# Two fused transformer layers on 8 cores: side work moved to other steps, modulation rows computed four at a time in column groups, and the last half of the tokens handed to the second layer in two pieces

## The chip, the cores and the metric

The kernel runs on the 8 cores of one Trainium2 chip, one program for all, each core with its own input. Cores 0 to 3 lie on one die, 4 to 7 on the other. The time of a run is that of the slowest core in device microseconds; lower is better. In the text PE is TensorE (matrix products), DVE is VectorE, ACT is ScalarE, POOL is GpSimd, and SP issues DMAs.

## The reference

Two layers, each with a modulated layer norm, an attention, a second modulated norm and a mixture of experts. Cut to what matters:

```python
def _layernorm(x, eps=1e-05):
    m, v = mean(x), var(x)
    return (x - m) / sqrt(v + eps)

# x: (2, 1024, 256); each layer l has its own c (2, 256) and wmod (256, 6 * 256)
mod = (silu(c) @ wmod).reshape(2, 6, 1, 256)
sa, ca, ga, sb, cb, gb = (mod[:, i] for i in range(6))
ga = (2 * (ga >= 0) - 1) * maximum(abs(ga), 0.25)        # gb alike
h = _layernorm(x) * (1 + ca) + sa
x = x + ga * attention(h)
h = _layernorm(x) * (1 + cb) + sb
x = x + gb * experts(h)
# layer 0: softmax attention, 16 heads, keys and queries of 16 latent and 16 rotary
#          columns, values of 16; 32 experts of width 96, the 8 best of each token
# layer 1: linear attention (elu + 1), output / (q . sum of keys);
#          8 experts of width 128, the 2 best, and a shared expert of width 512
```

## The kernel before

Each core takes 256 of the 2048 tokens as its own result, but computes layer 0 for all 1024 tokens of its batch, since layer 1's keys and values need them. The 1024 tokens are two halves (chunks) of 512, which are four tiles of 128. Each engine has its own instruction stream, written out in program order with explicit semaphores. The stages are these:

- Prologue: norm of x, latents, then `slots`. A slot is one use of a pair of PSUM banks; there are two pairs, so slot e waits until slot e-2 was emptied. Kinds: `project` (keys and queries of four heads; ACT copies the high halves, DVE takes the low ones), `values`, and `maximum` (two products, reduced by DVE to row maxima for the softmax). `AFTER` says which slots follow which maximum. `BESIDE` lists the maxima behind which one product of the modulation rows (`modulate_row`, `modulate_gate`) stands. ACT copies rows to `mod_row`; SP spreads them over the partitions; POOL limits the gates. The stretch ends with `max_transposes(0)` and `max_row(0)`, whose DMA the first scores wait for.
- Attention of layer 0: 64 steps of four scores, four exponentials (ACT) and four value products; `COUNTS` and two a step thereafter put the remaining slots into steps. `BESIDE_STEP` puts in the softmax denominators (`spread`) and the output projection of the first half. `RECIP0`, `STATS0`, `XHAT0`, `TR0`, `LOGITS0`, `EXP0` and `WT0` are step numbers of DVE's, PE's and ACT's part in the norm and routing of the first half. `root_begin` and `root_step` compute an inverse square root by iteration on DVE.
- Experts of layer 0: two chunks of 24 blocks `tau`. A block is a gate product (6 matmuls), an up product (6), and `down` of block tau-2 (12). `second_chunk(tau)` holds the second half's denominators, projection, norm and routing at the blocks `RECIP1`, `SPREAD1`, `OUT1`, `XHAT1`, `TR1`, `LOGITS1`, `EXP1`, `WT1`; `next_layer` does the first half's entry into layer 1. POOL splits expert weights into two halves of 16 bits meanwhile.
- Entry of the last half into layer 1: norm, transposes, keys and values, with `keep_clock` matmuls (results unused) between them. Then attention and experts of layer 1 for the core's own two tiles.

The two lines that set the step and block numbers before are:

```python
RECIP0, STATS0, XHAT0, TR0, LOGITS0, EXP0, WT0 = 35, 49, 52, 54, 56, 57, 61
RECIP1, SPREAD1, OUT1, XHAT1, TR1, LOGITS1, EXP1, WT1 = 1, 4, 6, 11, 13, 15, 16, 20
```

The lines of the trace that the text names most: L835 maximum, L799 project, L806 values slot, L815 modulation row, L874 `keep_clock`, L921 score, L935 value product, L941 spread, L784 transposes of the norm, L956 logits, L993 transposes of the routing, L1088 gate and up, L1161 down, L1042 keys and values (all PE); L1304 low halves, L1312 reduction of a maximum, L1250 and L1256 to L1258 the root, L1274 normalised x, L1439 last step of the routing weights (all DVE).

## Time and profile before

| | us |
|---|---|
| median of 3 runs (range) | 553.51 (551.13 to 556.36) |
| the profiled execution, its own time | 553.62 |
| its span, slowest core (core 5) | 551.7 |
| spans of the other cores | 539.2 to 548.1 |
| busy: PE, DVE, ACT, POOL | 504.2, 369.6, 263.5, 180.6 |

The time of an execution is about 1.9 us more than the span of its slowest core. Busy shares are averages over stages with different limits, so each stage has to be read by itself.

### The profile page before, as it was taken

The numbers are of one execution on the slowest core, as the hardware profiler recorded it, in microseconds if no ns is written. First come the engines' busy times: TensorE is split into PE (matmuls) and PEld (weight loads), VectorE is DVE, ScalarE is ACT, GpSimd is POOL, SyncE is SP. The second block draws the span as 40 slices with busy tenths as digits, with TensorE's granted clock in tenths as the row PEclk, the third lists the DMA queues.
The fourth block names the chain that finished last, engine by engine and source line by source line (L and its number), as shares of the span: only waits on it lengthen the run. The fifth ranks groups of instructions, "written<-read, shape, count | busy, mean of one in ns | idle before, by whom it ended". The sixth has DMA issues, their size and how long they took to land.

```text
span 551.7 us, 7899 instructions; the slowest of 8 cores (539.2 to 551.7 us)
## 1 busy us (share of the span) xinstructions
PE 504.2 (91%) x2902; PEld 230.5 (42%) x2902; DVE 369.6 (67%) x605; ACT 263.5 (48%) x485; POOL 180.6 (33%) x303
## 2 busy tenths in 40 slices
PE   8889988999999987788979998999999999978896
PEld 4322322222222222132335655665655565644574
DVE  4579787888889878934265576874765546575644
ACT  2523567777877766368521242423433163231531
POOL 4400982000000537619994099992000000020000
PEclk9779899999999999789988998999999999999898
DMA  5752640530000122303335134441212112000000
GB/s 154 216 132 46 160 112 1 122 129 1 11 5 8 26 105 67 115 1 95 125 120 167 59 114 137 132 139 62 92 58 76 40 58 68 29 29 1 1 1 21
DMA packets 19831, 41.85 MB, mean 76 GB/s; under 512 B 5118, under 2 KB 6878, under 8 KB 19564
## 3 DMA queue, kind: packets, MB, share of 16 engines
q1 hardware_dynamic: 15488, 23.58, 14.9%
q0 software_dynamic: 3568, 17.14, 9.9%
q10 hardware_dynamic: 736, 0.62, 0.5%
q8 instruction: 23, 0.38, 0.3%
q14 instruction: 16, 0.13, 0.1%
HBM read 33.42 MB, written 0.39 MB: 61 GB/s over the span
## 4 chain that ended last, share of the span: by engine, by line
PE 67%; DVE 20%; ACT 5%; issue 4%; DMA 2%; ACTq 1%; SPq 0%; DVEq 0%
PE psum L1088 22%; PE psum L1161 10%; PE psum L935 10%; PE psum L921 9%; DVE mpart L1312 6%; PE psum L835 4%; ACT shared L673 2%; PE psum L1042 2%; DVE arena L1274 2%; DVE arena L1304 2%; DVE st L1239 1%; PE psum L790 1%; DVE arena L1579 1%; PE psum L946 1%; DVE shared L1565 1%
## 5 line engine op out<-in xcount | busy, mean ns | idle before, releaser
L1312 DVE TENSOR_REDUCE mpart<-psum 128x2 f16<-128x1024 f32 x128 | 150.7, 1217 | 24.6 <-PE psum L835 23.5
L1088 PE MATMUL psum<-arena 128*128 128x512 f16 (+1 forms) x720 | 156.6, 364 | 1.5 <-issue 0.8
L673 ACT ACTIVATE shared<-psum 128x512 f32<-128x512 f32 x256 | 133.7, 604 | 50.5 <-PE psum L921 50.4
L1565 DVE TENSOR_TENSOR shared<-psum,shared 128x512 f32<-128x512 f32 (+1 forms) x56 | 36.5, 652 | 102.3 <-PE psum L1088 94.3
L1088 PEld LDWEIGHTS psum<-arena 128*128 128x128 f16 x720 | 71.2, 100 | 63.8 <-issue 4.5
L718 ACT ACTIVATE shared<-psum 128x512 f32<-128x512 f32 (+1 forms) x60 | 33.2, 554 | 133.0 <-PE psum L1088 128.5
L921 PE MATMUL psum<-arena 97*128 97x512 f16 x256 | 81.8, 399 | 9.0 <-ACT shared L673 8.0
L1161 PE MATMUL psum<-arena,shared 128*128 128x256 f16 x648 | 81.9, 275 | 1.5 <-DVE shared L1482 1.3
L513 POOL CAST arena<-stage 128x256 f16<-128x256 f32 x114 | 44.4, 436 | 117.0 <-PE psum L935 95.3
L517 POOL TENSOR_TENSOR arena<-stage,arena 128x256 f16<-128x256 f32 x114 | 81.6, 745 | 1.6
L1161 PEld LDWEIGHTS psum<-arena,shared 128*128 128x128 f16 x648 | 62.8, 99 | 21.4 <-DVE shared L1482 3.0
L935 PE MATMUL psum<-shared,arena 128*32 128x512 f32 x512 | 71.5, 632 | 0.1
L921 PEld LDWEIGHTS psum<-arena 97*128 97x128 f16 x256 | 20.3, 99 | 84.0 <-ACT shared L673 61.2
L835 PE MATMUL psum<-arena 32*128 32x512 f16 x256 | 40.3, 400 | 11.6 <-DVE mpart L1312 8.7
L1482 DVE TENSOR_TENSOR shared<-arena,shared 128x512 f16<-128x512 f32 (+1 forms) x60 | 45.9, 765 | 1.6 <-ACT shared L711 1.6
L711 ACT ACTIVATE shared<-arena 128x512 f16<-128x512 f32 (+1 forms) x60 | 34.9, 581 | 10.2 <-DVE arena L1579 10.0
L537 POOL TENSOR_TENSOR arena<-arena,gate 128x256 f32<-128x256 f32 x2 | 1.4, 728 | 113.1 <-DMA arena<-in_bo 113.1
L835 PEld LDWEIGHTS psum<-arena 32*128 32x128 f16 x256 | 10.3, 91 | 58.0 <-DVE mpart L1312 33.3
L1579 DVE TENSOR_TENSOR arena<-onehot,shared 128x512 f32<-128x512 f32 x43 | 33.7, 783 | 0.0
L874 PE MATMUL psum<-arena 128*128 128x512 f16 (+1 forms) x87 | 23.5, 422 | 1.4 <-DVE arena L1235 1.4
L503 POOL DMA_DIRECT2D stage<-in_w_moe x19 | 10.8, 568 | 34.0 <-DMA arena<-arena 29.0
L935 PEld LDWEIGHTS psum<-shared,arena 128*32 128x32 f32 x512 | 10.2, 110 | 16.3 <-issue 10.6
(188 smaller groups left out, 383.4 us busy)
## 6 DMA issues: line engine op xcount, KB each, us to landing
stage<-in_w_moe POOLq DMA_DIRECT2D x19, 768.0 KB, 4.7
arena<-arena SPq DMA_DIRECT2D x48, 128.0 KB, 2.3
onehot<-routing_d SPq DMA_DIRECT2D x29, 192.0 KB, 2.8
onehot<-routing_d SPq DMA_DIRECT2D x28, 128.0 KB, 2.8
onehot<-routing_d SPq DMA_DIRECT2D x29, 64.0 KB, 2.6
arena<-in_wmod SPq DMA_DIRECT2D x1, 1536.0 KB, 12.5
arena<-in_wmod SPq DMA_DIRECT2D x1, 1024.0 KB, 7.4
onehot<-in_onehot POOLq DMA_DIRECT2D x1, 768.0 KB, 6.1
```

Of the source, the lines that this page charges most:

```text
L513: ins = v.tensor_copy(w_h[:, k, o], src[:, k, o])
L517: ins = v.tensor_tensor(w_l[:, k, o], src[:, k, o], w_h[:, k, o], ALU.subtract)
L673: nc.scalar.activation(probs[:, r % 2, i, :], bank[score_slot(h, r, i) % 3], ACT.Exp, scale=DH ** -0.5).then_inc(exp_done, 1)
L835: ins = mm(ps[:, o * CH:(o + 1) * CH], srcq[rows, g, 0, q * CH + t * P:q * CH + (t + 1) * P], srck[rows, g, 0, kh * CH:(kh + 1) * CH], sta ...
L921: mm(bank[slot % 3], kst[0:97, g, i, r * P:(r + 1) * P], qst[0:97, g, i, q * CH:(q + 1) * CH], start=True, stop=True).then_inc(s_ready, 1)
L935: ins = mm(bank[3][32 * i:32 * i + 32, :], vals[:, r, c:c + 32], probs[:, r % 2, i, :], start=(r == 0), stop=(r == NT - 1))
L1088: ins = mm(bank[b][:, 0:w], W[:, j, wh, o:o + P], h[:, k, cols], start=(n == 0), stop=(n == len(terms) - 1))
L1161: ins = mm(bank[t // 2][:, (t % 2) * D:(t % 2 + 1) * D], act_h[:, tau % 4, t * P:(t + 1) * P], W[:, jw, wh, 2 * D:3 * D], start=(j == 0 an ...
L1312: v.tensor_reduce(mpart[:, h % 2, kh, t * HG + 2 * j:t * HG + 2 * j + 2], ps.rearrange("p (o s) -> p o s", o=2), AX.X, ALU.max).then_inc(m ...
L1482: v.tensor_tensor(alo[:, tau % 4, 0:w], wgu[:, tau % 2, 0:w], ahi[:, tau % 4, 0:w], ALU.subtract).then_inc(s["a_ready"], 1)
L1565: v.tensor_tensor(gu[:, e, 0:w], bank[4][:, 0:w], sil[:, e, 0:w], ALU.mult).then_inc(s["u_read"], 1)
L1579: v.tensor_tensor(wgu[:, e, 0:w], weight, gu[:, e, 0:w], ALU.mult).then_inc(s["wgu_done"], 1)
```

## The change

- Prologue: the six modulation rows and the gates' broadcast products are replaced by ten products with one output row each, which write to partitions 0, 32, 64 and 96 of one bank (column groups), behind maxima 2, 3 and 4. The gates go as rows through SP to columns (`gcol`), are limited by POOL as 128x8, and reach all partitions through a DRAM tensor. DVE's broadcast of silu(c) (`scb`) is gone. SP's loads for head group 1 now wait for the first `mrow_ld`, and so do POOL's loads of `wo0` and its neighbours.
- Attention steps: `spread` 44 to 41, `out` 46 and 48 to 43 and 44, reciprocals one step earlier, statistics one tile a step from 45, the root one operation ahead of each of 11 slots from step 49, normalised x behind the last maximum, transposes at 55, ACT's two high halves inside step 56.
- Experts of layer 0: `SPREAD1`, `OUT1` and `XHAT1` one block later, `TR1`, `LOGITS1`, `EXP1` two, `WT1` one.
- Last half's entry: in two pieces of two tiles, normalised by ACT (scale and bias), with fewer `keep_clock` matmuls.
- Experts of layer 1: routing's second part on DVE behind block 0 and 1, PE's part at block 3.

```diff
-BESIDE_STEP = {44: ("spread",), 46: ("out", 0), 48: ("out", 1)}
+BESIDE_STEP = {41: ("spread",), 43: ("out", 0), 44: ("out", 1)}
-BESIDE = (2, 4, 5, 6, 8, 9, 10, 12, 13, 14)
+MOD_ROWS = ((0, 1), (1, 0), (1, 1), (0, 2), (1, 2))
+BESIDE = {2: ((0, 0), (1, 0), (2, 0), (3, 0)), 3: ((0, 1), (1, 1), (2, 1), (3, 1)), 4: ((4, 0), (4, 1))}
...
-        RECIP0, STATS0, XHAT0, TR0, LOGITS0, EXP0, WT0 = 35, 49, 52, 54, 56, 57, 61
+        RECIP0, STATS0, ROOT0, TR0, LOGITS0, EXP0, WT0 = 34, 45, 49, 55, 56, 57, 61
-        RECIP1, SPREAD1, OUT1, XHAT1, TR1, LOGITS1, EXP1, WT1 = 1, 4, 6, 11, 13, 15, 16, 20
+        RECIP1, SPREAD1, OUT1, XHAT1, TR1, LOGITS1, EXP1, WT1 = 1, 5, 7, 12, 15, 17, 18, 21
...
             def modulate_row(n, k):
-                if (n, k) == (2, 0):
-                    pe.wait_ge(row_copied, 1)
-                l, o = divmod(n + 1, 2)
-                ins = mm(bank[(3, 0, 3)[n]][0:1, :], sc[:, k, l:l + 1], wmod[:, l, k, o * 2 * D:(o + 1) * 2 * D],
+                l, o = MOD_ROWS[n]
+                return mm(bank[(3, 0)[n // 4]][32 * (n % 4):32 * (n % 4) + 1, :], sc[:, k, l:l + 1],
+                          wmod[:, l, k, o * 2 * D:(o + 1) * 2 * D], start=(k == 0), stop=(k == KT - 1))
...
-            keep_clock(W1[:, 0, 0, :], 6, 14)
-            norm_tr(2, 1)
-            keep_clock(W1[:, 0, 0, :], 6, 12)
-            pe.wait_ge(hlo_ready, 2 * KT * NC)
-            for t in range(CT):
-                keys_values(CT + t, 4 + t)
-            keep_clock(W1[:, 0, 0, :], 2, 8)
+            keep_clock(W1[:, 0, 0, :], 6, 8)
+            for p in range(2):
+                pe.wait_ge(xh_ready, 2 * NT + CT + 2 * (p + 1))
...
+                keep_clock(W1[:, 0, 0, :], 6, 4)
+            for p in range(2):
+                pe.wait_ge(hlo_ready, KT * (NC + 1 + p + 1))
+                for t in range(2 * p, 2 * p + 2):
+                    keys_values(CT + t, late_bank(t))
+            keep_clock(W1[:, 0, 0, :], 4, 4)
...
                 for e in (*slots_at(n, False), *slots_at(n, True)):
+                    if 0 <= e - spans[ROOT0][0] < ROOT_OPS:
+                        inverse_root(0, CT, e - spans[ROOT0][0])
...
+            dve.wait_ge(dve_self, own[0])
+            xhat(1, 0)
             modulated(1, 0)
```

What stands in a row on the engines at three places follows; line numbers are those of each kernel (a maximum is L835 before and L861 in the change, its reduction L1312 and L1347).

PE in the prologue, from the values slot to the second projection of head group 1, before:

```order
L806 MATMUL psum<-stage,arena 128x256 x12
L835 MATMUL psum<-arena 128x512 x2
L815 MATMUL psum<-arena,sc 1x512
L835 MATMUL psum<-arena 128x512 x4
L815 MATMUL psum<-arena,sc 1x512
L835 MATMUL psum<-arena 128x512 x2
L815 MATMUL psum<-arena,sc 1x512
L835 MATMUL psum<-arena 128x512 x2
L815 MATMUL psum<-arena,sc 1x512
L835 MATMUL psum<-arena 128x512 x2
L799 MATMUL psum<-arena 128x512 x3
L799 MATMUL psum<-arena,wt_place 128x512 x3
```

and in the change:

```order
L843 MATMUL psum<-stage,arena 128x256 x12
L861 MATMUL psum<-arena 128x512 x2
L850 MATMUL psum<-arena,sc 1x512 x4
L861 MATMUL psum<-arena 128x512 x2
L850 MATMUL psum<-arena,sc 1x512 x4
L861 MATMUL psum<-arena 128x512 x2
L850 MATMUL psum<-arena,sc 1x512 x2
L861 MATMUL psum<-arena 128x512 x6
L836 MATMUL psum<-arena 128x512 x3
L836 MATMUL psum<-arena,wt_place 128x512 x3
L861 MATMUL psum<-arena 128x512 x8
```

All ten row products now stand behind three maxima, and from there on nothing but maxima and projections is left, up to the values slot.

DVE in the attention steps 50 to 53, the root before:

```order
L1249 TENSOR_SCALAR sd<-mv 128x4
L1250 TENSOR_SCALAR rs<-sd 128x4
L1312 TENSOR_REDUCE mpart<-psum 128x2 x2
L1256 TENSOR_TENSOR root<-rs 128x4
L1257 SCALAR_TENSOR_TENSOR root<-root,sd 128x4
L1258 SCALAR_TENSOR_TENSOR rs<-root,rs 128x4
L1256 TENSOR_TENSOR root<-rs 128x4
L1257 SCALAR_TENSOR_TENSOR root<-root,sd 128x4
L1258 SCALAR_TENSOR_TENSOR rs<-root,rs 128x4
L1312 TENSOR_REDUCE mpart<-psum 128x2 x2
```

and in the change, where `spans[ROOT0][0]` is the first slot of step 49:

```order
L1275 BN_AGGR mv<-st 128x2 x4
L1283 TENSOR_SCALAR sd<-mv 128x4
L1347 TENSOR_REDUCE mpart<-psum 128x2
L1285 TENSOR_SCALAR rs<-sd 128x4
L1347 TENSOR_REDUCE mpart<-psum 128x2
L1287 TENSOR_TENSOR root<-rs 128x4
L1347 TENSOR_REDUCE mpart<-psum 128x2
L1289 SCALAR_TENSOR_TENSOR root<-root,sd 128x4
L1347 TENSOR_REDUCE mpart<-psum 128x2
```

The same eleven operations stand one ahead of each maximum instead of in bunches.

PE in the first blocks of layer 0's experts, up to the first spread of the second half, before and then in the change:

```order
L1111 MATMUL psum<-wt_place,onehot 128x512
L1161 MATMUL psum<-arena,shared 128x256 x12
L1088 MATMUL psum<-arena 128x512 x6
L941 MATMUL psum<-wt_place,arena 128x512
L1088 MATMUL psum<-arena 128x512 x6
```

```order
L1135 MATMUL psum<-wt_place,onehot 128x512
L1185 MATMUL psum<-arena,shared 128x256 x12
L1112 MATMUL psum<-arena 128x512 x12
L1135 MATMUL psum<-wt_place,onehot 128x512
L1185 MATMUL psum<-arena,shared 128x256 x12
L1112 MATMUL psum<-arena 128x512 x6
L967 MATMUL psum<-wt_place,arena 128x512
```

A whole block (gate, up, the routing product and down) now stands ahead of the spread.

## Rows read from the trace of the kernel before

**Rows 1.** Spans of the cores, with mean granted TensorE clock.

```profile
core 2: 548.1 us, clock 0.966
...
core 5: 551.7 us, clock 0.957
```

**Rows 2.** The chain that ended last, shares by engine.

```profile
PE 67%; DVE 20%; ACT 5%; issue 4%; DMA 2%; ACTq 1%; SPq 0%; DVEq 0%
```

**Rows 3.** Who PE waited for, core 5: us, times, longest.

```profile
PE psum L835 <- DVE mpart L1312: 8.7, 10, 2.1
...
PE psum L784 <- DVE arena L1274: 5.6, 5, 3.1
PE psum L941 <- DMA wt_place<-sparts: 2.8, 1, 2.8
...
PE psum L1088 <- DVE arena L1567: 0.2, 1, 0.2
```

**Rows 4.** PE in the prologue: start, busy us, line, operation [idle before].

```profile
28.98 1.03 PE L874 MATMUL psum<-arena 81*128 81x512 f16 x4
...
35.09 1.86 PE L815 MATMUL psum<-arena,sc 128*1 128x512 f32 x2
...
41.16 1.02 PE L815 MATMUL psum<-arena,sc 128*1 128x512 f32 x2
```

**Rows 5.** DVE in the prologue.

```profile
27.79 0.87 DVE L1357 TENSOR_SCALAR arena<-arena,sc 128x128 f32<-128x128 f32 x4
...
44.04 1.34 DVE L1304 TENSOR_TENSOR arena<-psum,arena 128x512 f16<-128x512 f32 x2 [0.27 <-ACT arena L602]
45.29 4.61 DVE L1312 TENSOR_REDUCE mpart<-psum 128x2 f16<-128x1024 f32 x4
```

**Rows 6.** PE, four value products in column groups.

```profile
71.27 1.06 PE L935 MATMUL psum<-shared,arena 128*32 128x512 f32 x8
```

**Rows 7.** Stretches: length, busy us of PE, PEld, DVE, ACT, POOL, granted clock, DMA share, GB/s.

```profile
211.26:238.36 27.10, 20.52 (x107) 5.09 (x106) 23.51 (x36) 13.37 (x25) 17.88 (x35) 0.87 0.30 93
42.50:56.20 13.70, 12.86 (x50) 4.12 (x51) 12.94 (x13) 4.47 (x8) 0.94 (x1) 1.00 0.27 62
165.90:168.70 2.80, 2.80 (x20) 0.68 (x19) 2.46 (x3) 2.41 (x6) 0.00 (x0) 1.00 0.09 23
```

**Rows 8.** DVE's groups from 213.7 to 234.1 us: busy, mean ns, idle before.

```profile
L1274 DVE TENSOR_SCALAR arena<-x,mv,rs 128x256 f32<-128x256 f32 x4 | 2.1, 568 | 0.0
...
L1239 DVE BATCH_NORM_STATS2 st<-x 128x6 f32<-128x256 f32 x2 | 0.7, 413 | 0.0
```

**Rows 9.** PE, first half: transposes of the norm, and later the logits.

```profile
237.43 1.09 PE L784 MATMUL psum<-ident,arena 128*128 128x128 f32 x8
...
245.69 1.97 PE L956 MATMUL psum<-gw,arena 128*128 128x32 f32 x16
```

**Rows 10.** PE in layer 0's experts: a gate, spread, six up products behind it, norm's transposes.

```profile
282.23 1.46 PE L1088 MATMUL psum<-arena 128*128 128x512 f16 x6
286.52 0.61 PE L941 MATMUL psum<-wt_place,arena 48*128 48x512 bf16 x1 [2.84 <-DMA wt_place<-sparts]
287.06 2.74 PE L1088 MATMUL psum<-arena 128*128 128x512 f16 x6
...
333.62 1.97 PE L784 MATMUL psum<-ident,arena 128*128 128x128 f32 x8 [3.15 <-DVE arena L1274]
```

**Rows 11.** PE's block 19, and DVE's last step of the second half's routing weights.

```profile
360.00 2.75 PE L1088 MATMUL psum<-arena 128*128 128x512 f16 x12
...
363.01 0.63 DVE L1439 TENSOR_TENSOR prob<-prob,red 128x128 f32<-128x128 f32 x1
```

**Rows 12.** Entry of the last half: DVE's normalised x, ACT's table load, PE's keys and values.

```profile
490.68 2.17 DVE L1274 TENSOR_SCALAR arena<-x,mv,rs 128x256 f32<-128x256 f32 x4
...
490.38 1.28 ACT L751 ACT_TABLE_LOAD   x1
...
496.94 5.35 PE L1042 MATMUL psum<-arena 128*128 128x512 f16 x24 [0.36 <-DVE arena L1398]
```

266 lines of the change are left out of this document (157 added, 109 removed).

## The prediction

> **What bounds the kernel now.** I read the cores first: core 5 sets the time with 551.7 us, core 2 follows with 548.1 [rows 1], the fastest needs 539.2. The profiled execution took 553.6 us, so 1.9 us lie outside its span; it stands 0.1 us from the median, and the sum below is made against it. The chain of waits is PE for 67% and DVE for 20% [rows 2]: most of the time is products back to back, which this change leaves alone. What it can win is where PE stands. The table of PE's waits names three such places that the change touches: maxima behind DVE (8.7 us), the norm's transposes behind DVE's normalised x (5.6 us, one of them 3.1), the spread behind a DMA (2.8 us) [rows 3]. Beside each I looked at the granted clock, since after a wait products take twice as long: six matmuls of an expert block 2.74 us where it takes 1.46 at full clock [rows 10].
>
> **Prologue.** Removed from DVE is its broadcast of silu(c), 0.87 us and a memset [rows 5]; the first maximum waits for four fillers that end at 30.0 us anyway [rows 4], so I count 0.75. A row product takes 1.02 us at 2.4 GHz and 1.86 at 1.2 GHz [rows 4]. Four value products in four column groups take 1.06 together [rows 6], the nearest row to a group of four row products. So the ten products of the change cost 1.06 + 1.06 + 2 x 1.02 = 4.2 us (the last two share a column group), all ahead of the sixth maximum, where two products, 2.0 us, stood before. DVE needs 4.61 / 4 = 1.15 us a maximum [rows 5] and PE 0.4, so a group of 1.06 behind a maximum is just covered, and the last two in a row stall DVE by 2.04 + 0.4 - 1.15 = 1.3. Part of that is met before too, where the clock was low on those products (1.86). I take +1.0.
> Behind it both orders are paced by DVE. There PE was busy 12.86 of 13.7 us at clock 1.00 [rows 7], and about 6.5 us of that were row and gate products, which are gone. What is left is 0.4 us of PE for 1.15 of DVE, and two projections: PE is idle over half the time. If the clock falls, maxima are still covered, but a projection isn't: its two thirds reach ACT 0.65 and 1.3 us later, and DVE, which waited 0.27 us for it [rows 5], waits about 1.25 more; twice. Then come values, transposes, projections and fillers ahead of the first score, some 5 us by the fillers' quarter microsecond each [rows 4], of which about a third, 1.75, would be lost until the clock rises. All together +4.2 if the clock falls, 0 if not; I take a bit over half, +2.25. ACT's five row copies and SP's five loads replace three, two and one and lie beside DVE's maxima; POOL's work on the gates shrinks to small operations and two DMAs, needed only for the first output projection at step 43. SP's loads for head group 1 start later, at the first `mrow_ld`, but are needed only at step 8, 22 us on by 2.8 a step. Sum of the prologue: -0.75 + 1.0 + 2.25 = **+2.5** (-1.5 to +5.5).
> First the row, then a rule on it: the granted clock was 1.00 with PE busy 94% of that stretch [rows 7]. The Trainium skill, "TensorE: Matmul & The Clock Gate", Part 1, says that the throttled state is the default and that activity releases it. By that rule the unfilled prologue would run at 1.2 GHz and cost the full +4.2, which gives 544. The trace can't decide it, as no stretch before is so thinly filled.
>
> **Attention steps.** Steps 49 to 54 took 27.10 us; a plain step takes 2.8, with DVE 2.46 busy [rows 7]. DVE was busy 23.5 of the 27.1 and is the bound there. Of this, normalised x (2.1 us) moves behind the last maximum, into steps without maxima, and four statistics (4 x 0.41) move to steps 45 to 48 [rows 8], where each finds the 0.3 us a step that DVE has free. Left are about 19.8 us plus small gaps, 21. The transposes (1.09 us, of which 0.9 on the path [rows 9]) go to step 55. So 27.1 - 0.9 - 21 = 5.2 won; spread and output projections in steps 41 to 44 move load from later to earlier ones and cost 0.5. The reciprocals' DMA has two and a half steps, 7 us, where it had four. Behind step 54 products at half clock cost some 2 us, half of the logits' 1.97 among it [rows 9], because PE had stood in bunches; spaced evenly PE is busy about 17 of 21 us, as where the clock stayed at 1.00, and I take 1.3 of it as won. **-6.0** (-9 to -1; the low end if each of the eleven operations waits for POOL, which is as busy as before, and the clock stays down).
>
> **Experts of layer 0.** `SPREAD1` one block later puts up, routing product, down and gate, 1.3 + 0.2 + 1.3 + 1.3 us, between the gate that ends at 283.7 and the spread: PE comes at 287.8, the DMA landed at 286.5 [rows 10]. The wait of 2.84 goes, and with it the half clock behind it: 1.3 on the six up products (2.74 for 1.46), as much on the twelve of down behind them, 0.4 on two small ones, together 3.0. **-5.8** (-2.3 on a core that kept its clock). `TR1` two blocks later, `XHAT1` one: PE comes one block, 3.9 us, later against DVE's normalised x; its wait was 3.15, so that goes, with the slow products behind it: 0.9 on the transposes (1.97 for 1.09) and as much on the gate that follows [rows 9, 10]. **-5.0** (-2). Not all is won: `WT1` moves by one only while the routing weights, at `EXP1` + 2, move by two. The weights, behind block 18, were done at 363.6, while block 19's gate, the first half of its twelve products, ended at 361.3 [rows 11], and in the change PE asks for them just there. That is a new wait of 2.3 us at block 21, and queued behind it on PE are the up product and all that DVE and ACT do with it. With 0.7 for a lower clock after it: **+3.0** (+0.5 to +5).
>
> **Entry of the last half.** Pieces: add, statistics, sqrt, scale for two tiles end 1 us before the four did, and ACT normalises (four tiles on DVE took 2.17 us, beside POOL). But ACT now loads the table for the exponential, 1.28 us [rows 12], only behind its second piece, where it was hidden, and no high half can start before it. Counted from 490.68, where DVE began with all four tiles: first piece's scale 1.1 earlier, ACT's pieces to 492.5, table and its dummy to 493.9, high, full and low halves 2.0: keys and values start at 495.9 instead of 496.94: **-1.0**. PE runs out of fillers at 493.9 and stands 2.0 us there; if the clock falls the first 3 us of 5.35 double (+1.5 as the upper end; -1.3 the lower).
>
> **Tail.** The second part of the routing leaves the way of the first block on DVE, but PE's 18 queued products covered it, up to a wait of 0.2 [rows 3]: **-0.3** with what follows it (-0.5 to +1, if DVE now comes late to block 2).
>
> **Sum.** 2.5 - 6.0 - 5.8 - 5.0 + 3.0 - 1.0 - 0.3 = -12.6, so core 5 ends at 539.1. Core 2, 3.6 us shorter, would end at about the same if it has lost 3 to 4 less to low clocks (its mean is higher, 0.966 for 0.957 [rows 1]). With eight cores 12 us apart the slowest will be another one; I add 1.0. 540.1 + 1.9 = **542.0 us**.
>
> **Rivals.** (1) The prologue keeps its clock, since each projection is six matmuls in a row: its term is +0.25, and fewer cores fall behind. 542 - 2.25 - 0.75 = 539. For it: short waits in attention left the clock at 1.00. Against it: PE would be idle over half the time. (2) Wins shrink: DVE's bound steps give 2 only, as the root's operations still wait for POOL, the block-21 wait costs 5, and the prologue +3. 542 + 4 + 2 + 1 = 549. (3) Slower than before: the clock stays at 1.2 GHz through the thinned steps. A step's 2.76 us of products take twice that, so about 5.2 instead of 3.5 us in six steps and of 2.9 in the eight steps from 41: 6 x 1.7 + 8 x 2.3 = 28. That decides against the change once some eight steps run so; half of it, with 2 more for the prologue, gives 542 + 14 + 2 = 558, all of it 572, and I name 561. For it, clock 0.87 over steps 49 to 54 [rows 7]; against it, the evenly filled steps before had 1.00. (4) The column groups don't run beside each other: ten products at 1.02 are 10.2 instead of 4.2, +6, so 548. Against it stand the value products [rows 6].
> The Trainium skill, "TensorEngine Tiling (Array Packing)", Key Properties, says that tiles execute in parallel but that changing the tiling mode drains the engine. The value products agree with the first; what a drain costs no row here shows.
>
> **How the numbers follow.** A measurement of this kernel can tell about 1% from no change, 5.5 us. Forecast around 542: 0.45. Rival 1, 539: 0.2. Rival 2, 549: 0.25. Rival 3, 561: 0.06. Rival 4, 548: 0.04. Faster by over 1% is below 548.0: most of the forecast (0.43), rival 1, and four in ten of rivals 2 and 4: 0.74. Slower by over 1% is above 559: rival 3 and a rest, 0.07. Within: 0.19. The range from 534 to 553 takes in rivals 1, 2 and 4, and leaves out what lies below (both low ends of attention and prologue, 0.06) and rival 3 with the worst of rival 2 (0.11).
>
> **What the trace after would show.** Right: no wait for the spread and none over 1 us for the norm's transposes; a wait of about 2 us ahead of the second routing transposes; steps 49 to 54 in 20 to 23 us with one small operation ahead of each reduction; four row products in about 1.1 us (1.9 at half clock); a granted clock well under 1 between the fifth maximum and the first score; keys and values starting 1 us earlier against the last block. Wrong: steps over 24 us, a first score more than 5 us later than 60.4, or PE at half speed in steps 41 to 54.

## The result, and the profile after

| | before | changed |
|---|---|---|
| median of 20 executions each | 555.5 us | 550.2 us |
| ratio, 95% interval | | 0.994 (0.991 to 0.997) |
| profiled execution, slowest core | 553.6 us, 551.7 | 549.3 us, 547.3 |
| median of the eight cores' spans | 543.9 us | 545.2 us |

The forecast was 542.0 us, 2.1% below before; measured is 0.6% below. (In some executions some of the cores were granted 0.81 of the clock from about 60 to 180 us, whichever kernel ran; wherever that was so, the numbers below are medians over the other, undisturbed cores, their count is given, and a whole time is read only where all eight were undisturbed.)

The cores of the changed kernel, against [rows 1]:

```profile
core 0: 542.4 us, clock 0.954
core 1: 547.3 us, clock 0.948
...
core 5: 546.2 us, clock 0.948
```

Between the two profiled executions the slowest core gained 4.4 us and the median core lost 1.3. Core 5, on which the whole forecast was read, had been the outlier of one execution: it is the slowest core in only one of the eleven undisturbed executions of the kernel before whose cores were recorded later. That profiled execution was also a quick one for its other cores: in those eleven the median core took 546.5 us (543.6 to 548.3), and in eleven undisturbed executions of the changed kernel 544.3 us (543.5 to 545.2). So over many executions the median core gained about 2 us, and the differences of medians below, against one trace, are too unfavourable by some 3.5 us in their sum; in which stage that lies isn't known.

With eight traces each can be cut into stages by the first start of a line. The stages are: up to the first score; first to last score (attention); the experts of layer 0, from their first gate to the first key and value sum; and the rest. Between the last score and the first gate lie another 3.3 us in every kernel.

| stage, us | before, median (core 5) | changed, median (core 5) | difference of medians (core 5) | forecast for core 5 |
|---|---|---|---|---|
| up to the first score | 57.1 (60.4) | 63.4 (62.8) | +6.3 (+2.4) | +2.5 |
| attention | 201.4 (203.4) | 196.7 (196.9) | -4.7 (-6.5) | -6.0 |
| experts of layer 0 | 217.2 (219.7) | 216.0 (216.0) | -1.2 (-3.7) | -7.8 |
| entry and tail | 64.9 (64.9) | 66.4 (67.1) | +1.5 (+2.2) | -1.3 |

The waits of PE on core 1, the slowest one, against [rows 3] (us, times, longest):

```profile
PE psum L861 <- DVE mpart L1347: 7.3, 14, 1.3
PE psum L947 <- ACT shared L696: 7.0, 15, 0.6
PE psum L1017 <- DVE prob L1470: 4.5, 1, 4.5
PE psum L935 <- DVE m L1352: 3.0, 4, 2.3
...
PE psum L972 <- DVE arena L1402: 1.0, 1, 1.0
```

The wait for the spread's DMA (2.8 before) is gone, that for the norm's transposes has shrunk from 5.6 to 1.9, of which 1.6 stand in the very first norm at 15 us. Third in the list is a wait that the change made: the routing transposes of block 21. The last two are new as well: the last transposes of maxima, and the output projection of the second half (L972).

**Prologue.** PE on core 1 between the fifth maximum and the first score, against [rows 4] (start, busy, line, operation, idle before):

```profile
31.23 1.89 PE L850 MATMUL psum<-arena,sc 128*1 128x512 f32 x8
...
39.82 0.39 PE L861 MATMUL psum<-arena 32*128 32x512 f16 x2 [1.32 <-DVE mpart L1347]
...
47.23 1.46 PE L836 MATMUL psum<-arena 81*128 81x512 f16 x3 [0.52 <-DVE mpart L1347]
48.49 1.49 PE L836 MATMUL psum<-arena,wt_place 81*128 81x512 f16 x3
...
54.78 2.74 PE L843 MATMUL psum<-stage,arena 81*128 81x256 f16 x12 [0.53 <-DVE mpart L1347]
...
61.79 1.49 PE L836 MATMUL psum<-arena,wt_place 81*128 81x512 f16 x3
...
64.35 1.49 PE L947 MATMUL psum<-arena 97*128 97x512 f16 x3
```

Four row products in four column groups (x8 is four products of two passes) took 1.89 us, the time that one takes at 1.2 GHz [rows 4], and 1.04 us on cores 2, 4 and 5, whose clock was full there: the groups do run beside each other, and rival 4 is out. From 44 us on everything takes its half-clock time: three products of a projection 1.49 us instead of 0.81, twelve for the values 2.74 instead of 1.48. From that values slot to the first score it took 9.5 or 9.6 us on all eight cores, where the kernel before took 5.3 to 5.6. The stretches of the same core show the granted clock (the column behind POOL), against the 1.00 of [rows 7]:

```profile
30.00:40.00 10.00, 8.68 (x36) 1.19 (x34) 5.13 (x5) 4.15 (x9) 0.00 (x0) 0.66 0.58 135
40.00:50.00 10.00, 6.59 (x24) 1.74 (x22) 8.53 (x9) 1.79 (x3) 2.37 (x8) 0.68 0.04 1
50.00:60.00 10.00, 7.55 (x29) 2.99 (x30) 5.52 (x8) 2.24 (x6) 1.07 (x2) 0.50 0.21 54
60.00:70.00 10.00, 9.53 (x32) 2.90 (x30) 6.26 (x8) 5.68 (x11) 3.70 (x6) 0.63 0.56 140
```

**Attention.** Steps 49 to 54, on core 5 from the first score of step 49 to that of step 55 as in [rows 7], took 19.97 us at a clock of 0.98, where [rows 7] has 27.10 and 0.87. DVE is busy 19.80 us of it:

```profile
211.08:231.05 19.97, 16.68 (x103) 4.14 (x99) 19.80 (x29) 13.29 (x26) 18.88 (x38) 0.98 0.28 87
```

That isn't all of the stage. Cut at the same scores in all traces:

| us, median (core 5) | before | changed |
|---|---|---|
| steps 0 and 1 | 9.4 (8.7) | 7.3 (7.3) |
| steps 2 to 40 | 114.7 (115.3) | 114.4 (114.4) |
| steps 41 to 48 | 26.8 (26.8) | 26.5 (26.5) |
| steps 49 to 54 | 25.6 (27.1) | 20.0 (20.0) |
| step 55 to the last score | 24.3 (25.5) | 28.6 (28.7) |

Two steps at the start, which the change's side work doesn't touch, gave 2.1 us by the medians. There most cores of the kernel before had lost their clock, here core 1, before and changed; core 7 of the kernel before kept 1.00 and took 7.20 us:

```profile
54.86:64.26 9.40, 8.41 (x30) 1.77 (x30) 7.46 (x9) 5.32 (x11) 8.86 (x7) 0.64 0.58 135
64.35:71.60 7.25, 6.78 (x32) 1.70 (x30) 5.47 (x6) 4.34 (x8) 3.59 (x6) 0.79 0.82 181
```

And behind step 54 time was lost: the norm's transposes stand there now (0.9 us), DVE is late with the last maxima, and PE, which waits 2.28 us for them on seven of the eight cores (1.70 on core 0), comes back at half clock: four value products in groups take 1.94 us, 1.06 in [rows 6].

```profile
231.94 0.58 PE L935 MATMUL psum<-id,m 128*4 128x128 f16 x4 [2.28 <-DVE m L1352]
...
235.06 1.94 PE L961 MATMUL psum<-shared,arena 128*32 128x512 f32 x8
```

**Experts.** The norm's transposes run without a wait, against [rows 10]; the routing transposes of block 21 wait 4.47 us (4.1 to 4.5 on the eight cores) and are themselves slow:

```profile
330.24 1.04 PE L821 MATMUL psum<-ident,arena 128*128 128x128 f32 x8
...
360.85 0.96 PE L1017 MATMUL psum<-ident,prob 128*32 128x128 f32 x4 [4.47 <-DVE prob L1470]
```

What DVE did meanwhile (L1616, L1513 and L1630 are block 20's gate product, its scaling and its split; L1466 to L1470 are the weights):

```profile
355.70 0.69 DVE L1616 TENSOR_TENSOR shared<-psum,shared 128x512 f32<-128x512 f32 x1
356.31 2.38 DVE L1513 TENSOR_TENSOR shared<-arena,shared 128x512 f16<-128x512 f32 x1
358.62 0.88 DVE L1630 TENSOR_TENSOR arena<-onehot,shared 128x512 f32<-128x512 f32 x1
359.42 0.27 DVE L1466 TENSOR_REDUCE red<-prob 128x4 f32<-128x128 f32 x1
...
360.28 0.52 DVE L1470 TENSOR_TENSOR prob<-prob,red 128x128 f32<-128x128 f32 x1
```

PE asks for the weights as soon as block 21's gate is through, and DVE first has a whole block's 3.7 us of work in front of them, the same three operations as in the kernel before. What differs is the scaling: 2.38 us on seven cores (on core 0 it is the split, 2.82), while the median of all 480 scalings is 0.68. GpSimd was converting weights (a CAST) through all of it:

```profile
356.38 2.56 POOL L542 CAST arena<-stage 128x256 f16<-128x256 f32 x6
```

That is so throughout these traces: all 44 scalings of the changed kernel's eight cores that took over 1.5 us, and all 33 of the kernel before, ran almost wholly beside a CAST of GpSimd. Of the other 436 in the changed kernel only 19 did, and the 79 that ran mostly beside GpSimd's other operations stayed at or under 1.2 us.

**Entry and tail.** Keys and values start at 490.51 us on core 1, 10.2 behind the first sums, where [rows 12] has 10.1: nothing won. Then comes a wait of 1.36 us between the second sums, one of 0.74, and on core 1 products at half clock, here L1235 and L1247:

```profile
499.06 1.16 PE L1084 MATMUL psum<-arena 128*128 128x129 f32 x8 [1.36 <-DVE arena L1499]
500.95 2.18 PE L1235 MATMUL psum<-arena,wsel 128*128 128x136 f32 x8 [0.74 <-DVE arena L1704]
...
504.69 3.40 PE L1247 MATMUL psum<-arena,wsel 128*128 128x256 f32 x8
```

On core 3, with the same two waits, the clock stayed up:

```profile
499.72 1.16 PE L1084 MATMUL psum<-arena 128*128 128x129 f32 x8 [1.36 <-DVE arena L1499]
501.62 1.19 PE L1235 MATMUL psum<-arena,wsel 128*128 128x136 f32 x8 [0.74 <-DVE arena L1704]
```

From the first sums to the end cores 0, 3 and 7 need 64.3 to 64.6 us, core 6 65.9, the other four 67.0 or 67.1: the core either keeps its clock or it doesn't.

### The profile page after: what moved, and what is told of

Its sections match the earlier page's. It is cut to its first block, busy times and chain, and to the rows that moved or that the text cites. A ratio compares the mean times of both kernels' runs of the same rounds, so it can differ in the third digit from the quotient of the medians.

```text
span 547.3 us, 7878 instructions; the slowest of 8 cores (542.4 to 547.3 us)
## 1 busy us (share of the span) xinstructions
PE 497.3 (91%) x2888; PEld 229.3 (42%) x2888; DVE 373.4 (68%) x603; ACT 266.2 (49%) x492; POOL 168.1 (31%) x298
## 4 chain that ended last, share of the span: by engine, by line
PE 63%; DVE 22%; ACT 7%; issue 6%; DMA 1%; ACTq 1%; DVEq 0%
PE psum L1112 20%; PE psum L961 9%; PE psum L1185 9%; PE psum L947 9%; DVE mpart L1347 8%; PE psum L861 4%; DVE arena L1630 2%; ACT shared L696 2%; PE psum L836 2%; DVE shared L1616 2%; PE psum L1066 2%; PE psum L972 1%; PE psum L827 1%; DMA x<-in_x 1%; DVE st L1270 1%
## 5 line engine op out<-in xcount | busy, mean ns | idle before, releaser
L1347 DVE TENSOR_REDUCE mpart<-psum 128x2 f16<-128x1024 f32 x128 | 150.9, 1218 | 23.3 <-PE psum L861 22.5
L1112 PE MATMUL psum<-arena 128*128 128x512 f16 (+1 forms) x720 | 155.9, 363 | 1.4 <-issue 0.8
L1616 DVE TENSOR_TENSOR shared<-psum,shared 128x512 f32<-128x512 f32 (+1 forms) x56 | 36.5, 652 | 93.2 <-PE psum L1112 83.6
L1185 PE MATMUL psum<-arena,shared 128*128 128x256 f16 x648 | 80.8, 273 | 1.5 <-DVE shared L1513 1.3
L961 PE MATMUL psum<-shared,arena 128*32 128x512 f32 x512 | 69.9, 619 | 0.1
L1513 DVE TENSOR_TENSOR shared<-arena,shared 128x512 f16<-128x512 f32 (+1 forms) x60 | 49.8, 830 | 1.7 <-ACT shared L734 1.6
L861 PE MATMUL psum<-arena 32*128 32x512 f16 x256 | 41.1, 405 | 9.9 <-DVE mpart L1347 7.3
L1630 DVE TENSOR_TENSOR arena<-onehot,shared 128x512 f32<-128x512 f32 x43 | 34.4, 799 | 0.0
L861 PEld LDWEIGHTS psum<-arena 32*128 32x128 f16 x256 | 10.2, 91 | 52.7 <-DVE mpart L1347 28.1
L532 POOL DMA_DIRECT2D stage<-in_w_moe x19 | 10.8, 569 | 46.0 <-DMA arena<-arena 41.0
L900 PE MATMUL psum<-arena 128*128 128x512 f16 (+1 forms) x73 | 20.7, 432 | 1.4 <-DVE arena L1266 1.4
L1339 DVE TENSOR_TENSOR arena<-psum,arena 128x512 f16<-128x512 f32 x16 | 10.6, 689 | 10.3 <-ACT arena L631 10.2
```

The costliest lines, as they stand in the source:

```text
L861: ins = mm(ps[:, o * CH:(o + 1) * CH], srcq[rows, g, 0, q * CH + t * P:q * CH + (t + 1) * P], srck[rows, g, 0, kh * CH:(kh + 1) * CH], sta ...
L961: ins = mm(bank[3][32 * i:32 * i + 32, :], vals[:, r, c:c + 32], probs[:, r % 2, i, :], start=(r == 0), stop=(r == NT - 1))
L1112: ins = mm(bank[b][:, 0:w], W[:, j, wh, o:o + P], h[:, k, cols], start=(n == 0), stop=(n == len(terms) - 1))
L1185: ins = mm(bank[t // 2][:, (t % 2) * D:(t % 2 + 1) * D], act_h[:, tau % 4, t * P:(t + 1) * P], W[:, jw, wh, 2 * D:3 * D], start=(j == 0 an ...
L1347: v.tensor_reduce(mpart[:, h % 2, kh, t * HG + 2 * j:t * HG + 2 * j + 2], ps.rearrange("p (o s) -> p o s", o=2), AX.X, ALU.max).then_inc(m ...
L1513: v.tensor_tensor(alo[:, tau % 4, 0:w], wgu[:, tau % 2, 0:w], ahi[:, tau % 4, 0:w], ALU.subtract).then_inc(s["a_ready"], 1)
```

## The experiments

**Theory T**: three places each lose time to one cause. In the prologue, in the entry's second sums and behind the last maxima TensorE goes to 1.2 GHz because it isn't filled; at block 21 the routing transposes come one block too early. The parts add. **Rivals**: the order itself costs the prologue (R1: row products in groups, gates over DRAM), the wait at block 21 comes back two blocks later (R2), the parts are coupled (R3, R5, R6), the two pieces of the entry are worth something (R4).

### Fillers in the prologue: two, three, four

The last number is 2, and 3 and 4 in the next two kernels.

```diff
                 fill_slot(e)
+                if slots[e][0] == "maximum" and slots[e][1] > 4:
+                    keep_clock(up16[0][:, 0, :], 2, 2)
```

> The changed kernel with two filler products of 512 columns behind each of the maxima 5 to 15 of the prologue, in bank 2. In the changed kernel the first score starts at a median of 63.5 us over the cores, 6.4 later than before, and the slots behind the row products run with 0.61 us per maximum and 1.49 us per three projection products, against 0.39 and 0.81 before. Theory T, the clock: the unfilled slots keep TensorE at 1.2 GHz. It expects 0.39 us maxima and 0.8 us projections from about 45 us on, the first score at 58.0 to 60.0 us, and the whole 3.5 to 5.5 us below the changed kernel (544.5 to 546.5). Rival R1, the order: four row products at once and the gates' way over DRAM cost it. It expects the first score within 1 us of 63.5 and the whole at 549 to 551, or up to 3 us more where two half-clock fillers (0.9 us) exceed the gap of 0.5 us in front of a maximum.

Measured: first score at a median of 62.3 us, 1.1 us earlier only, the other stages to 1 us as in the changed kernel, the whole 551.3 us in an execution with all cores undisturbed. By the bounds as written T missed; R1 had the whole, and the first score but for 0.2 us. But the trace says why. Core 1 kept a full clock to 43 us, PE busy 4.01 of the last 5.00 us of it with gaps of 0.2 to 0.6 us, and then it fell all the same:

```profile
30.00:40.00 10.00, 9.17 (x48) 1.98 (x40) 8.41 (x9) 4.72 (x10) 0.25 (x1) 1.00 0.46 102
40.00:50.00 10.00, 9.38 (x30) 1.88 (x28) 8.63 (x9) 1.19 (x2) 3.20 (x9) 0.67 0.30 49
50.00:60.00 10.00, 10.00 (x34) 4.28 (x34) 3.87 (x7) 3.32 (x8) 1.63 (x3) 0.50 0.14 18
```

PE is busy 10.00 of 10.00 us in the third stretch, where every product takes its half-clock time. Two fillers don't decide between T and R1, so the number was raised.

> The changed kernel with three filler products of 512 columns behind each of the maxima 5 to 15 instead of the two of the run before it, where the granted clock still fell at 43 us on core 1 and the first score started at a median of 62.3 us. A maximum and three fillers take 1.05 us at full clock, against the 1.15 us of VectorE's reduction. Theory T, the clock: with the idle time gone the fall of the clock behind 43 us is gone too, the four projections ahead of the first score take 0.81 us each instead of 1.49, and the first score starts at 57.5 to 59.5 us. Rival R1, the order (row products in column groups, gates over DRAM): first score at 62 to 65 us whatever the clock; where the clock falls all the same, the four products take 1.9 us a maximum and add up to 5 us (63 to 68).

> The same with four fillers: a maximum and four fillers take 1.26 us at full clock, so TensorE is never idle there and sets the pace, 0.1 us a maximum behind VectorE. Theory T: clock full to the first score, which starts at 58 to 60 us, about 1 us later than with three if three suffice, and earlier than with three if those don't. Rival R1: 63 us or later. Both runs together tell whether the activity of TensorE or the order of the work costs the 6.4 us.

Measured: with three fillers the first score starts at 57.3 us (median of six undisturbed cores), with four at 57.7 us: as early as in the kernel before (57.1), 6 us earlier than in the changed one, and 0.2 and 0.3 us below T's bounds. The other stages are to 1.2 us as in the changed kernel (attention 196.6 and 196.0 us, experts 216.7 and 217.2), except on cores 4 and 5 with three fillers, which are left out: their experts took 235 and 239 us at a low clock. Two undisturbed executions with four fillers took 545.4 and 545.8 us. The same stretches of core 1 with three fillers, and its values slot, last projection and first score:

```profile
30.00:40.00 10.00, 9.93 (x54) 2.68 (x52) 7.51 (x7) 4.64 (x10) 0.00 (x0) 1.00 0.59 133
40.00:50.00 10.00, 9.32 (x42) 2.64 (x41) 9.44 (x11) 1.91 (x4) 3.45 (x10) 1.00 0.16 41
50.00:60.00 10.00, 8.83 (x47) 3.81 (x47) 6.35 (x11) 5.65 (x13) 1.63 (x3) 0.96 0.23 66
```

```profile
51.21 1.48 PE L843 MATMUL psum<-stage,arena 81*128 81x256 f16 x12
...
54.90 0.81 PE L836 MATMUL psum<-arena,wt_place 81*128 81x512 f16 x3
...
56.42 0.81 PE L947 MATMUL psum<-arena 97*128 97x512 f16 x3
```

From the values slot to the first score it is 5.2 us, on all eight cores. Nothing of the order was undone, and the whole 6 us came back: R1 is out. The fillers stand behind maxima 5 to 15 only, so the loss lay there and behind, and not at the row products, which were as slow as before on core 0 (1.88 us a group). One filler more behind each of eleven maxima makes the difference between 62.3 and 57.3.

### The prologue of before in the changed kernel

The edit takes back the diff of the prologue on all five queues (about 120 lines: row products and gates one behind a maximum again, gates made by GpSimd on all partitions).

> The changed kernel with the prologue of the kernel before: single row products behind the maxima 2 to 10, the gates as products of 128 x 128 x 512 behind 9 to 14, gates computed by GpSimd on all partitions; attention, experts and entry as changed. Theory T, the parts add: the first score is back at a median of 57 us, attention stays at 197, experts at 216, the rest at 66.5, and the whole is 5.5 to 7 us below the changed kernel (543 to 545). Rival R3, the parts are coupled: the side work of attention finds GpSimd's output weights or the other loads later or on another beat, attention and experts lose 2 us or more again, and the whole is at 546 or above.

Measured: first score 56.8 us, attention 196.9, experts 215.6, rest 66.3 (six cores), three undisturbed executions 543.1 to 545.1 us, ratio to before 0.986 (0.981 to 0.991). The stages behind the prologue are those of the changed kernel to 0.5 us, as T expected; R3 is out.

### Routing transposes one block later

```diff
-        ... LOGITS1, EXP1, WT1 = 1, 5, 7, 12, 15, 17, 18, 21
+        ... LOGITS1, EXP1, WT1 = 1, 5, 7, 12, 15, 17, 18, 22
```

> The changed kernel with the second routing transposes at block 22 instead of 21, nothing else. Theory T: TensorE's wait of 4.5 us ahead of them (4.1 to 4.5 on all cores) is lost outright, since the weights are computed in the block before; a block takes about 8 us, so one block later the wait is under 0.7 us, the half-clock products behind it (0.96 us for two gate and up products) go as well, and the experts of the first layer take 211 to 212 us instead of 216. The whole is 4 to 5 us below the changed kernel (545 to 546). Rival R2: the rows are stored and fetched again for the second chunk two blocks later, so the wait comes back at blocks 24 to 26 as a wait for the weighted products; then the experts take 214 us or more and the whole is at 548 or above.

(A block doesn't take 8 us, as the expectation says: 48 blocks take 216 us, so it is 4.5.) Measured: experts 211.1 us (216.0 in the changed kernel), ratio to before 0.986 (0.980 to 0.991). The transposes on core 1 run in 0.60 us and without a wait:

```profile
359.29 0.60 PE L1017 MATMUL psum<-ident,prob 128*32 128x128 f32 x4
```

The profiled execution took 543.6 us, 5.6 less than the changed kernel's; the four undisturbed ones have a median of 543.1, 2 us under T's bounds. One number in a table was worth 5.0 us, which is T's price; no wait came up at blocks 24 to 26 (R2 out), and one of 0.8 us did ahead of a down product, just before the transposes' new place (356.7 us on core 1).

The wait needn't be 4.5 us in the changed order. On core 4 of the kernel with the old entry (below), which keeps the transposes at block 21, DVE's scaling took 1.07 us, having ended before the CAST that stretched it elsewhere, and PE waited 1.98:

```profile
351.21 1.07 DVE L1492 TENSOR_TENSOR shared<-arena,shared 128x512 f16<-128x512 f32 x1
354.28 0.61 PE L1003 MATMUL psum<-ident,prob 128*32 128x128 f32 x4 [1.98 <-DVE prob L1449]
```

So it was on core 6 there and on cores 4 and 6 with the prologue of before (1.98 to 2.02 us), and these four took 210.6 to 212.0 us for the experts. On the other 52 cores of the seven runs with this order the wait was 4.1 to 4.5. The stretched operation makes 1.3 of the 2.5 us between the two waits; PE, which comes 1.0 us earlier against DVE's product on the cores that wait long, most of the rest.

### The constants of the second chunk alone, on the kernel before

```diff
-        ... WT1 = 1, 4, 6, 11, 13, 15, 16, 20
+        ... WT1 = 1, 5, 7, 12, 15, 17, 18, 22
```

> The kernel before with one part of the change alone: the second chunk's side work one or two blocks later (spread 5, output rows 7, norm 12, transposes 15, logits 17, exponentials 18), with the routing transposes at block 22. Everything ahead of the experts is as before. Theory T, the parts add: the experts of the first layer take 210.5 to 212 us instead of a median of 217.2, because the waits ahead of the spread and of the norm transposes go; the first score (57), attention (201) and the rest (65) stay; the whole is 5 to 7 us below the kernel before. Rival R5: the waits go because the changed attention finishes GpSimd's or the DMA queues' work earlier against the blocks, or because PE comes to them later on another beat; then this kernel's experts take 214 us or more.

Measured: experts 210.5 us, the median of eight cores (T), 6.7 less than before. The granted clock was 0.81 on all cores up to 180 us (attention 211 us) and the tail took 71.5 to 72.9 us on four of them, so the whole (557.6 against 564.9 us) isn't read; in the experts, between the two, it was 1.00. R5 is out: the gain belongs to the numbers, and not to the changed attention ahead of them.

### The attention part alone, on the kernel before

```diff
-BESIDE_STEP = {44: ("spread",), 46: ("out", 0), 48: ("out", 1)}
+BESIDE_STEP = {41: ("spread",), 43: ("out", 0), 44: ("out", 1)}
+ROOT_OPS = 11
...
-        RECIP0, STATS0, XHAT0, TR0, LOGITS0, EXP0, WT0 = 35, 49, 52, 54, 56, 57, 61
+        RECIP0, STATS0, ROOT0, TR0, LOGITS0, EXP0, WT0 = 34, 45, 49, 55, 56, 57, 61
```

with `inverse_root` and its place between the maxima.

> The kernel before with the attention part of the change alone: side work of the first chunk at steps 41, 43 and 44, its statistics at steps 45 to 48, and the eleven steps of the root between the maxima of steps 49 to 54. Theory T: the time from the first to the last score is 195.5 to 197.5 us on undisturbed cores instead of a median of 201.4, first score 57, experts 217 and the rest 65 as before; the whole 4 to 5 us below the kernel before. Rival R6: part of the 4.7 us came from the later first score of the changed kernel, behind which loads and maxima are further on when the steps start; then attention takes 199 us or more here.

Measured: 197.5 and 197.0 us of attention on two undisturbed cores, inside T's bounds, and not R6's 199. The six others took 205.1 to 207.7, and all eight of the run with the constants, with the attention of before under the same granted clock, 209.5 to 213.3: 4.2 us less by the medians (207.0 and 211.2). Behind step 40, where the clock was full again, all eight cores can be read: 73.1 to 75.1 us (median 73.8) for steps 41 to the last score, against 77.3 in the trace of before and 78.1 with the constants alone. So the attention part is worth 3.5 to 4.3 us there, without the changed prologue. The other half of the changed kernel's 4.7 us, the 2.4 in steps 0 to 40, is not this edit's: the two cores took 123.9 and 121.9 us for them, and before 124.0. As far as R6 says that part of the 4.7 came from elsewhere, it holds; that the later first score is the cause isn't shown, since one of the two cores had it with its first score at 54.6 us. The ratio to before, 0.994 (0.987 to 1.001), can't tell the whole from no change.

### The entry in one piece, and the entry with fillers

The first edit takes back the diff of the entry (the late scales, the pieces on ScalarE and VectorE, the banks of the turned pieces); the late router stays.

> The changed kernel with the entry of the last half into the second layer in one piece again, norm by VectorE, fillers 14, 12 and 8; the prologue, attention, experts and the place of the last router as changed. Theory T: the two pieces gained nothing (last key and value products start 10.2 us after the first sums, 10.1 before) and the tail lost about 1 us to a lower clock; with one piece the time from the first sums to the end is 64.8 to 66.0 instead of 66.5, the whole 0.5 to 1.5 us below the changed kernel (548.5 to 549.5). Rival R4: the two pieces gained 1 us and the late router lost it, so that this kernel is 1 us slower than the changed one (551) and its time from the first sums to the end 67.5.

Measured: 64.1 to 64.6 us from the first sums to the end on all eight cores, 2.0 less than the changed kernel's median and 0.2 or more below T's bounds, with experts and attention as there (216.2 and 196.6 on four undisturbed cores). The whole (557.8 to 569.4 us, ratio 1.012, 1.006 to 1.018) isn't read; the stage is, and R4's 67.5 is out.

```diff
             for k in range(2):
                 keys_values_sum(1, k)
+                keep_clock(W1[:, 0, 0, :], 4, (6, 3)[k])
```

> The changed kernel with nine fillers more and nothing else: six behind the first half of the second sums, in TensorE's wait of 1.36 us, three behind the second half, in the wait of 0.74 us. In the changed kernel the time from the first sums to the end is 64.3 us on the cores whose granted clock stays full there and 67.0 on five whose clock falls at about 500 us. Theory T, the clock is the whole loss: 64.2 to 65.0 us on every core, first score 63.5, attention 196.5, experts 216 as in the changed kernel, the whole 1.5 to 2.5 us below it. The rival R4: the fall has another cause (VectorE's and ScalarE's shorter pieces leave TensorE idle further on), and three or more cores stay at 66 to 67.

Measured: 63.7 to 64.8 us on all eight cores, none at 66. Core 1, with the fillers in the two gaps:

```profile
497.19 1.46 PE L900 MATMUL psum<-arena 128*128 128x512 f16 x6
498.70 1.16 PE L1084 MATMUL psum<-arena 128*128 128x129 f32 x8
499.70 0.81 PE L900 MATMUL psum<-arena 128*128 128x512 f16 x3
500.60 1.19 PE L1236 MATMUL psum<-arena,wsel 128*128 128x136 f32 x8
```

So the clock is the whole of the loss, and without it both forms take the same 64.5: the two pieces are worth nothing and cost nothing. The one undisturbed execution took 547.7 us, within T's bounds (1.5 to 2.5 us below the changed kernel's 549.3).

### Put together

Prologue of before, routing transposes at block 22, entry in one piece:

> The changed kernel with three of its parts undone or mended: the prologue of the kernel before, the second routing transposes at block 22, and the entry of the last half in one piece. What is left of the change is the side work of attention, the root in pieces, the later blocks of the second chunk and the later last router. If the parts add (theory T), the stages are: first score 57, attention 196.5 plus 3.3, experts 211, the rest 64.5, in all 532 to 533 of span and 535.5 for the whole, 3.0 to 4.0% below the kernel before. The rival, coupled parts (R3): the experts or the rest lose 2 us or more of it, and the whole is at 538 or above.

The same with the entry in two pieces and the nine fillers:

> As the run before, but with the entry in two pieces as in the changed kernel and nine more fillers: six behind the first half of the second sums, in TensorE's wait of 1.36 us, and three behind the second half, in the wait of 0.74 us. Theory T says that the two pieces cost 2.7 us only on the cores whose granted clock falls at about 500 us (67.0 us from the first sums to the end against 64.3 on those that keep it) and are worth nothing otherwise: the rest is 64.0 to 65.0 on all cores, and the whole within 1 us of the run before it. The rival R4: the two pieces are worth 1 us once the clock is kept, the rest 63.3 and the whole 1 us below it; or the clock falls all the same and the rest stays at 66 to 67.

| us, median of cores | cores | first score | attention | experts | rest | span |
|---|---|---|---|---|---|---|
| before | 8 | 57.1 | 201.4 | 217.2 | 64.9 | 543.9 |
| changed | 8 | 63.4 | 196.7 | 216.0 | 66.4 | 545.2 |
| one piece | 8 | 56.8 | 196.7 | 210.7 | 64.8 | 532.8 |
| two pieces, fillers | 8 | 57.3 | 196.4 | 210.7 | 64.8 | 532.5 |

Both add up as T expected, to 1 us in every stage; the rest took 65.1 to 65.3 us on four cores of the second, just over T's 65.0. Undisturbed executions took 536.5 and 537.1 us (one piece) and 536.8 and 537.4 (two), against 548.3 and 550.9 of the kernel before in the same session: 2.3% less, by the means of these pairs. The times are 1 to 2 us over the 535.5 expected, and the percentage is under the 3 to 4 expected, also because the kernel before ran faster there than in its first three runs.

The whole change with its own prologue, and mended by fillers and one number only:

> The whole change kept (prologue in column groups, gates over DRAM, two pieces at the entry, late router) and mended with TensorE's fillers and one number only: three fillers behind each of the maxima 5 to 15, the second routing transposes at block 22, nine fillers between the second sums. Theory T: first score 57, attention 196.5 plus 3.3, experts 211, rest 64.8, a span of 532 to 534 and a whole of 535.5 to 537.5, the same as with the prologue and the entry of before. The rival: the parts that the fillers replace were worth something (rival R1, or R4 with the pieces), and this kernel is 2 us or more off 536.5 in either direction.

Measured on two undisturbed cores: first score 56.2 and 60.2 us, attention 197.0 and 195.9, experts 211.3 and 211.2, rest 64.7 and 64.7, spans 532.6 and 535.2: T's, with one core 1 us over and its first score 3 us late. The whole (549.9 us against 564.9 of before) isn't read.

Fillers also ahead of the last maxima, with the new prologue and the entry in one piece:

```diff
                 free_slot(slot)
+                if h == HALVES - 1:
+                    keep_clock(srck[:, 0, 0, :], slot % 3, 8)
                 pe.wait_ge(m_ready, h + 1)
```

> The new prologue with three fillers a maximum, routing transposes at block 22, the entry in one piece, and eight more fillers (1.7 us) ahead of the last transposes of maxima, at step 54, where TensorE waits 1.7 to 2.3 us for VectorE and its granted clock then falls to half for 5 us. Theory T: the wait stays but is filled, the row products at 232 us take 1.07 us instead of 1.94, attention takes 194.5 to 195.5 us instead of 196.5, and the whole is 534 to 536. The rival: the clock falls there for what comes behind (norm transposes and logits that wait for VectorE 4.5 us in sum), so attention stays at 196.5 and the whole at 536.5.

Measured on four undisturbed cores: attention 198.0, 196.8, 193.4 and 197.9 us. The value products behind the wait take 1.07 us, as T said, on all of them; but on cores 0, 1 and 5 the clock falls near the next unfilled place, the logits, and the value products behind them take 1.94, here on core 0:

```profile
224.05 1.90 PE L886 MATMUL psum<-arena 128*128 128x512 f16 x8
...
228.58 1.07 PE L949 MATMUL psum<-shared,arena 128*32 128x512 f32 x8
...
233.81 1.94 PE L970 MATMUL psum<-gw,arena 128*128 128x32 f32 x16 [0.78 <-DVE arena L1402]
...
237.25 1.94 PE L949 MATMUL psum<-shared,arena 128*32 128x512 f32 x8
```

Core 4, with the same gaps, kept its clock and is the one with 193.4, 1 us better than T's bounds; the other three are the rival's. Its logits took the same 1.94 us, so that is their time at full clock:

```profile
233.83 1.94 PE L970 MATMUL psum<-gw,arena 128*128 128x32 f32 x16 [0.78 <-DVE arena L1402]
...
237.06 1.06 PE L949 MATMUL psum<-shared,arena 128*32 128x512 f32 x8
```

The candidate without those last fillers, once more against before:

> The changed kernel with three fillers behind the maxima 5 to 15, the second routing transposes at block 22, and the entry in one piece. Theory T, the parts add: on undisturbed cores first score 57, attention 196.5 plus 3.3, experts 211, rest 64.6, a span of 532.5 and a whole of 535.5 to 537.5, 3.0 to 3.8% below the kernel before. The rival: the fillers' activity in the prologue is answered with a lower clock later (as in the runs at a granted clock of 0.81 from 60 to 180 us), attention takes 200 us or more on most cores in every execution, and the whole is at 541 or above.

Measured on four undisturbed cores: 57.3, 195.7, 210.4, 64.5, span 532.5 us; the one undisturbed execution took 539.4 us against 551.8 and 555.1 of before in the same session, 2.2% and 2.8% less. The stages are T's, and the rival's slower attention isn't there. The expected 535.5 to 537.5 was missed by 2 us, and with it the 3.0 to 3.8%: the slowest core of that execution had 537.3, where the median had 532.

## Why the prediction missed, step by step

The last two terms were right: the slowest core of the changed kernel is 1.1 us behind core 5 (taken 1.0), and 2.0 us lie outside its span (taken 1.9). On core 5, for which the sum was made, the stages give -5.5 where it says -12.6. That is the 7.1 us of the miss, and it sits in two steps; two others came out near their numbers without being right inside.

**Experts, -5.8 - 5.0 + 3.0 = -7.8; measured -3.7 on core 5, -1.2 by the medians. This is the step that failed, on both sides.** Both saved waits were foreseen for the right reason, and both went. The half clock behind them was there on core 5 as the rows were read (six matmuls in 2.74 us, transposes in 1.97 [rows 10]). Still, with the block-21 wait out of the way core 5 needs 211.0 us, 8.7 less than before, where -10.8 stood: of the 6.0 us of waits only 4.4 are gone in sum, since new ones of 1.0 (the output projection, L972) and 0.8 (a down product) came up, which the sum put at nothing. The half clock made the other 4.4. The median core saves 6.1 (in the changed kernel) or 6.7 (the constants alone on the kernel before), since core 5 is the extreme: the half clock cost the others between nothing and 3.6 us. On six of the other seven cores the transposes took 1.09 or 1.10 us behind a wait of 2.1 to 3.2, here core 1, and on six the spread 0.39 behind a wait of 2.1 to 3.1:

```profile
325.05 1.09 PE L784 MATMUL psum<-ident,arena 128*128 128x128 f32 x8 [3.15 <-DVE arena L1274]
```

The prediction wrote "-2.3 on a core that kept its clock" beside the first of them and summed the other.

The new wait was named at its place and with its cause, and put at 2.3 + 0.7; it was 4.5, and its removal gave 5.0 (the upper bound). The 2.3 came from the weights' end in the trace of before, 363.6, against PE's gate, 361.3 [rows 11], with the scaling of that block at 0.86 us. On the four cores where the scaling took 1.07, the wait was 2.0, near that price. On the others it took 2.38 beside a CAST (or the split 2.8), and PE came 1.0 us earlier against DVE. So the mis-sized term is the wait at block 21: an operation of DVE stretched by 1.3 to 1.5 us, which core 5's trace of before doesn't show at that block, though it does at four others (1.7 to 2.1 us). That the CAST is what stretches it is inferred from its always being there; no run moved it.

**Entry and tail, -1.3; measured +2.2 on core 5, +1.5 by the medians.** This step failed too. The gain of 1.0 wasn't there: keys and values start 10.2 us behind the first sums, 10.1 before. The table load behind ScalarE's second piece is there (487.05 us, 1.28 long), as foreseen, and PE's last wait ahead of keys and values, 1.90 us, is for DVE's halves; which of the pieces' steps takes what the earlier statistics gave wasn't tried apart. The loss was foreseen as an upper end (+1.5, "if the clock falls"), but at the wrong place: at the wait of 1.9 us ahead of keys and values the clock held on the cores that were read; it fell 9 us later, behind the second sums, ahead of which the change had cut the fillers from eight to four. The price is 2.7 us on the cores it hits, and fillers alone brought it back.

**Prologue, +2.5; measured +2.4 on core 5, +6.3 by the medians.** The mechanism was right: nothing is lost but the clock, and groups of row products run in parallel. The full price of the clock, +4.2, was mis-sized in one of its parts: of the stretch from the values slot to the first score, "some 5 us", a third, 1.75, was taken as lost until the clock rises. It didn't rise: the stretch took 9.5 or 9.6 us on all eight cores (0.50 granted from 50 to 60 us on each) and 5.2 with three fillers, a loss of 4.3. Ahead of it the same comparison gives 1.8, where 2.5 were written; together 6.1 instead of 4.2. The number for core 5 is right by luck: it lost 4.2 us in that stretch against its own 5.3, and won 1.8 ahead of it, where two of its row products had run at half clock before (1.86 us [rows 4]) and the first two groups ran at full clock in the change (1.04). The Trainium skill, "TensorE: Matmul & The Clock Gate", Part 1, says that the throttled state is the default and that activity releases it. By that rule the prediction gave the full +4.2 and 544 us; the traces agree with it in direction, and the median core lost 1.9 us more than the +4.45 that the prologue's sum is then.

**Attention, -6.0; measured -6.5 on core 5, -4.7 by the medians. The number is right, the parts aren't.** Spread over the slots, the root's operations left DVE busy 19.8 of 20.0 us, and steps 49 to 54 took 20.0 us where 21 was written: the main part holds, and is 1 us better. Steps 41 to 48 won 0.3 where they were to cost 0.5. Behind step 54 the sum had 1.3 us won; 2.4 were lost there on core 5 (28.7 for 25.5 is 3.3, less the 0.9 of the transposes that moved), through the wait of 2.28 us for the last maxima and the half clock behind it. DVE is now so full that it is late there, and one of the root's operations took 1.57 us beside a CAST. (The 1.3 also rested on taking half of the logits' 1.97 us for half clock; they take 1.94 at full clock.) That makes -4.2 on core 5 from step 41 on. The 2.3 that bring it to -6.5 lie in steps 0 to 40, for which the prediction had nothing: the first steps of the kernel before had run at a low clock, and those of the changed kernel less so. That is luck.

**The rivals.** Rival 2 (549: smaller wins, 5 for the block-21 wait, +3 for the prologue; by its own parts it is 548.5) is what happened in the time, in the block-21 wait, and on core 5 in the prologue; its attention part was wrong, and it has nothing of the entry. Rival 1 fell with the granted clock of 0.50, rival 3 with 0.98 through steps 49 to 54, rival 4 with 1.89 us for four products.

What stays open: why of two cores with the same gaps one keeps its clock and the other doesn't (cores 1 and 3 at 500 us; cores 0 and 4 at 236 us), what gives the changed kernel its better first steps of attention, and whether the fillers' benefit in the best versions holds to better than 1% in the whole time, for which the undisturbed executions were too few.
